# Forget gate finished first, and two scans over triples in an LSTM step

## The diff under test

The triples of the first scan are, for each batch column, (0, tanh i, g) as factors and (1, 1, forget) as addends, so that the running value goes 1, 1 + tanh i, (1 + tanh i) * g + forget, and the last is the cell. Those of the second are (0, tanh o, tanh c) as factors and (-H_SCALE, -H_SCALE, high part) as subtrahends, so that it goes H_SCALE, H_SCALE * (1 + tanh o), and then that times tanh c, less the high part: the low part. The gate f has a PSUM bank of its own, and its four products come first among those that a step finishes; `forget` is made from it by itself. In the encoder i, g and o share a bank and one signal, in the decoder o has its own. Half of the cell is made for the next step by an instruction of its own. The encoder no longer makes the full state in each step, the decoder makes it behind the high part. The diff also makes the semaphores of `layer_norm` shared ones that count on, with the same instructions; that part is left out here.

```diff
-class Stream:
...
+class ScanStream:
...
+        self.cell_by = sb("cell_by", [P, B, 3])
+        self.cell_add = sb("cell_add", [P, B, 3])
+        self.cell = sb("cell", [P, B, 3])
+        self.c_half = sb("c_half", [P, B])
+        self.out_by = sb("out_by", [P, B, 3])
+        self.out_sub = sb("out_sub", [P, B, 3], F16)
+        self.out_rest = sb("out_rest", [P, B, 3], F16)
...
-        self.z_ifg = [ctx.enter_context(nc.psum_tensor(f"z_ifg{i}{tag}", [P, BANK], F32)) for i in range(2)]
-        self.z_o = [ctx.enter_context(nc.psum_tensor(f"z_o{i}{tag}", [P, BANK], F32)) for i in range(2)]
+        self.z_f = banks("z_f")
+        self.z_ig = banks("z_ig")
+        self.z_o = self.z_ig if shared else banks("z_o")
...
-        self.ifg_ready = sem("ifg_ready")
+        self.f_ready = sem("f_ready")
         self.o_ready = sem("o_ready")
+        self.ig_ready = self.o_ready if shared else sem("ig_ready")
...
-    def slot(self, k):
-
-        return GROUP - 1 - k % GROUP if self.reverse else k % GROUP
-
-    def z_ifg_of(self, k):
-        s = self.slot(k)
-        return self.z_ifg[k // GROUP % 2][:, s * 3 * B:(s + 1) * 3 * B]
-
-    def z_o_of(self, k):
-        s = self.slot(k)
-        return self.z_o[k // GROUP % 2][:, s * B:(s + 1) * B]
+    def columns(self, g):
+
+        if g == 1:
+            return self.z_f, B, 0
+        if g == 3:
+            return (self.z_ig, 3 * B, 2 * B) if self.shared else (self.z_o, B, 0)
+        return self.z_ig, (3 if self.shared else 2) * B, g // 2 * B
+
+    def z_of(self, k, g, width=B):
+        bank, pitch, at = self.columns(g)
+        s = GROUP - 1 - k % GROUP if self.reverse else k % GROUP
+        return bank[k // GROUP % 2][:, s * pitch + at:s * pitch + at + width]
+
+    def z_group(self, group, g, gates=1):
+
+        bank, pitch, at = self.columns(g)
+        z = bank[group % 2][:, 0:GROUP * pitch].rearrange("p (t n) -> p t n", t=GROUP)
+        return z[:, :, at:at + gates * B]
 
     def clear(self, dve):
 
-        dve.memset(self.gates[:, :], 0.0)
-        dve.memset(self.prods[:, :], 0.0)
-        dve.memset(self.out_gate[:, :], 0.0)
+        dve.memset(self.cell_by[:, :, :], 0.0)
+        dve.memset(self.cell_add[:, :, :], 1.0)
+        dve.memset(self.c_half[:, :], 0.0).then_inc(self.half_done, 1)
+        dve.memset(self.out_sub[:, :, :], -H_SCALE)
         dve.memset(self.out_scaled[:, :], 0.0).then_inc(self.scaled_done, 1)
-        dve.memset(self.tanh_c[:, :], 0.0).then_inc(self.tanh_done, 1)
-
+        dve.memset(self.out_by[:, :, :], 0.0).then_inc(self.tanh_done, 1)
 
 
     def pe_step(self, pe, U, t, k):
-        ifg, o = self.z_ifg_of(k), self.z_o_of(k)
+        i_out, f, g_out, o = (self.z_of(k, g) for g in range(GATES))
+        high, low = self.out_sub[:, :, 2], self.out_rest[:, :, 2]
 
         def product(out, g, part, h, last):
-            return pe.matmul(out, U[part][:, g * H:(g + 1) * H], h[:, :], start=False, stop=last,
-                             skip_group_check=True)
+            return pe.matmul(out, U[part][:, g * H:(g + 1) * H], h, start=False, stop=last, skip_group_check=True)
 
         pe.wait_ge(self.hi_ready, t + 1)
-        for g in range(3):
-            for part in (2, 1, 0):
-                product(ifg[:, g * B:(g + 1) * B], g, part, self.h_hi, False)
-        product(o, 3, 2, self.h_hi, False)
+        for out, g, parts in ((f, 1, (2, 1, 0)), (i_out, 0, (2, 1, 0)), (g_out, 2, (2, 1))):
+            for part in parts:
+                product(out, g, part, high, False)
         pe.wait_ge(self.lo_ready, t + 1)
-        for g in range(3):
-            ins = product(ifg[:, g * B:(g + 1) * B], g, 0, self.h_lo, True)
-        ins.then_inc(self.ifg_ready, 1)
-        for part in (1, 0):
-            product(o, 3, part, self.h_hi, False)
-        ins = product(o, 3, 0, self.h_lo, True)
-        ins.then_inc(self.o_ready, 1)
-
+        product(f, 1, 0, low, True).then_inc(self.f_ready, 1)
+        product(g_out, 2, 0, high, False)
+        product(i_out, 0, 0, low, True)
+        ins = product(g_out, 2, 0, low, True)
+        if not self.shared:
+            ins.then_inc(self.ig_ready, 1)
+        for part in (2, 1, 0):
+            product(o, 3, part, high, False)
+        product(o, 3, 0, low, True).then_inc(self.o_ready, 1)
 
 
     def act_step(self, act, t, k):
-        act.wait_ge(self.ifg_ready, t + 1)
-        act.activation(self.gates[:, 0:3 * B], self.z_ifg_of(k), ACT.Tanh,
-                       scale=1.0 / Z_SCALE).then_inc(self.gates_done, 1)
-        act.wait_ge(self.o_ready, t + 1)
-        act.activation(self.out_gate[:, :], self.z_o_of(k), ACT.Tanh, scale=1.0 / Z_SCALE).then_inc(self.o_done, 1)
-        act.wait_ge(self.c_done, t + 1)
-        act.activation(self.tanh_c[:, :], self.gates[:, 3 * B:4 * B], ACT.Tanh, scale=0.5)\
-           .then_inc(self.tanh_done, 1)
-
-
-
-    def dve_prods(self, dve, t):
-        dve.wait_ge(self.gates_done, t + 1)
-        dve.scalar_tensor_tensor(self.prods[:, :], self.gates[:, 0:2 * B], 1.0, self.gates[:, 2 * B:4 * B],
-                                 ALU.add, ALU.mult).then_inc(self.prods_done, 1)
+        act.wait_ge(self.f_ready, t + 1)
+        act.activation(self.forget[:, :], self.z_of(k, 1), ACT.Tanh, scale=1.0 / Z_SCALE)\
+           .then_inc(self.f_done, 1)
+        act.wait_ge(self.ig_ready, t + 1)
+        act.activation(self.cell_by[:, :, 1:3].rearrange("p b g -> p g b"),
+                       self.z_of(k, 0, 2 * B).rearrange("p (g b) -> p g b", b=B), ACT.Tanh,
+                       scale=1.0 / Z_SCALE).then_inc(self.ig_done, 1)
+        if not self.shared:
+            act.wait_ge(self.o_ready, t + 1)
+        act.activation(self.out_by[:, :, 1], self.z_of(k, 3), ACT.Tanh, scale=1.0 / Z_SCALE)\
+           .then_inc(self.o_done, 1)
+        act.wait_ge(self.cell_done, t + 1)
+        act.activation(self.out_by[:, :, 2], self.cell[:, :, 2], ACT.Tanh, scale=0.5).then_inc(self.tanh_done, 1)
+
+
+    def dve_forget(self, dve, t):
+        dve.wait_ge(self.f_done, t + 1)
+        dve.wait_ge(self.half_done, t + 1)
+        dve.scalar_tensor_tensor(self.cell_add[:, :, 2], self.forget[:, :], 1.0, self.c_half[:, :],
+                                 ALU.add, ALU.mult).then_inc(self.forgot, 1)
 
     def dve_cell(self, dve, t):
-        dve.wait_ge(self.prods_done, t + 1)
-        dve.scalar_tensor_tensor(self.gates[:, 3 * B:4 * B], self.prods[:, B:2 * B], 0.5, self.prods[:, 0:B],
-                                 ALU.mult, ALU.add).then_inc(self.c_done, 1)
+
+        dve.wait_ge(self.forgot, t + 1)
+        dve.wait_ge(self.ig_done, t + 1)
+        dve.tensor_tensor_scan(self.cell[:, :, :].rearrange("p b k -> p (b k)"),
+                               self.cell_by[:, :, :].rearrange("p b k -> p (b k)"),
+                               self.cell_add[:, :, :].rearrange("p b k -> p (b k)"), 0.0, ALU.mult, ALU.add)\
+           .then_inc(self.cell_done, 1)
 
     def dve_out(self, dve, t):
         dve.wait_ge(self.o_done, t + 1)
-        dve.tensor_scalar(self.out_scaled[:, :], self.out_gate[:, :], 1.0, H_SCALE, ALU.add, ALU.mult)\
+        dve.tensor_scalar(self.out_scaled[:, :], self.out_by[:, :, 1], 1.0, H_SCALE, ALU.add, ALU.mult)\
            .then_inc(self.scaled_done, 1)
 
-    def dve_state(self, dve, t, full=None):
-
-        full = self.h_full[:, :] if full is None else full
+    def dve_half(self, dve, t):
+        dve.wait_ge(self.cell_done, t + 1)
+        dve.tensor_scalar(self.c_half[:, :], self.cell[:, :, 2], 0.5, None, ALU.mult).then_inc(self.half_done, 1)
+
+    def dve_state(self, dve, t):
         dve.wait_ge(self.tanh_done, t + 2)
         dve.wait_ge(self.scaled_done, t + 2)
-        dve.tensor_tensor(self.h_hi[:, :], self.out_scaled[:, :], self.tanh_c[:, :], ALU.mult)\
+        dve.tensor_tensor(self.out_sub[:, :, 2], self.out_scaled[:, :], self.out_by[:, :, 2], ALU.mult)\
            .then_inc(self.hi_ready, 1)
-        dve.tensor_tensor(full, self.out_scaled[:, :], self.tanh_c[:, :], ALU.mult).then_inc(self.full_done, 1)
-
-    def dve_low(self, dve, t, full=None):
-
-        full = self.h_full[:, :] if full is None else full
-        dve.wait_ge(self.full_done, t + 2)
-        dve.tensor_tensor(self.h_lo[:, :], full, self.h_hi[:, :], ALU.subtract).then_inc(self.lo_ready, 1)
+
+    def dve_full(self, dve, full):
+        dve.tensor_tensor(full, self.out_scaled[:, :], self.out_by[:, :, 2], ALU.mult).then_inc(self.full_done, 1)
+
+    def dve_low(self, dve, t):
+
+        dve.wait_ge(self.hi_ready, t + 2)
+        dve.tensor_tensor_scan(self.out_rest[:, :, :].rearrange("p b k -> p (b k)"),
+                               self.out_by[:, :, :].rearrange("p b k -> p (b k)"),
+                               self.out_sub[:, :, :].rearrange("p b k -> p (b k)"), 0.0, ALU.mult, ALU.subtract)\
+           .then_inc(self.lo_ready, 1)
...
@@ -727,7 +759,7 @@
                     last_third(b - 1)
             last_third(B - 1)
 
```

(124 more changed lines are left out.)

## What the kernel has to compute

```python
def step(carry, xw):
    h, c = carry
    z = xw + h @ U
    i, f, g, o = jnp.split(z, 4, axis=-1)
    i = jax.nn.sigmoid(i)
    f = jax.nn.sigmoid(f)
    g = jnp.tanh(g)
    o = jax.nn.sigmoid(o)
    c = f * c + i * g
    h = o * jnp.tanh(c)
    return ((h, c), h)
...
h_fwd = _lstm(x @ Wf + bf, Uf, reverse=False)
h_bwd = _lstm(x @ Wb + bb, Ub, reverse=True)
latent = jnp.concatenate([h_fwd, h_bwd], axis=-1)
rep = jnp.broadcast_to(latent[:, None, :], (x.shape[0], x.shape[1], 2 * H))
dec = _lstm(rep @ Wd + bd, Ud, return_sequences=True)
return dec @ Wo + bo
```

## Baseline

| what | value |
|---|---|
| median time of 3 runs | 4652.97 us |
| profiled execution: its time | 4661.3 us |
| profiled execution: its span in the trace | 4659.6 us |
| TensorE (PE) busy | 3019.0 us, 65% |
| VectorE (DVE) busy | 2700.2 us, 58% |
| ScalarE (ACT) busy | 1687.0 us, 36% |
| time steps of a stream | 1101 |

### Profiler output for the unedited kernel

How to read it: one execution, slowest core, us unless ns; L and a number is a source line. 1 busy time by engine, 2 the same in 40 slices (tenths; PEclk the granted TensorE clock), 3 DMA queues, 4 the chain that set the end, 5 groups by cost and what they waited for, 6 DMA issues and landing times. The chain is left out here.

```text
span 4659.6 us, 178669 instructions
## 1 busy us (share of the span) xinstructions
PE 3019.0 (65%) x65505; PEld 2470.5 (53%) x65507; DVE 2700.2 (58%) x20738; ACT 1687.0 (36%) x10194; POOL 310.1 (7%) x662
## 2 busy tenths in 40 slices
PE   7969999999999999984444444444444444266386
PEld 3358888888888888873333333333333334166232
DVE  1267777777777777774555555555555555411287
ACT  1055555555555555552222222222222221011043
POOL 5000000000000000000000000000000000444300
PEclk8755555555555555555555555555555555555586
DMA  2010000000000000002000000000000000032000
GB/s 67 0 78 0 0 0 0 0 0 0 0 0 0 0 0 0 0 1 37 0 0 0 0 0 0 0 0 0 0 0 0 0 0 2 14 72 58 13 0 11
DMA packets 77975, 41.25 MB, mean 9 GB/s; under 512 B 64928, under 2 KB 72160, under 8 KB 76896
## 3 DMA queue, kind: packets, MB, share of 16 engines
q1 hardware_dynamic: 55361, 31.38, 2.5%
q10 hardware_dynamic: 17952, 4.46, 0.4%
q0 software_dynamic: 4608, 4.73, 0.4%
HBM read 23.60 MB, written 16.95 MB: 9 GB/s over the span
## 5 line engine op out<-in xcount | busy, mean ns | idle before, releaser
L461 PE MATMUL z_ifg_dec<-h_hi_dec,U 128*128 128x4 f16 x9909 | 441.6, 168 | 1062.6 <-DVE h_hi_dec L512 1062.6
L461 PEld LDWEIGHTS z_ifg_dec<-h_hi_dec,U 128*128 128x128 bf16 (+1 forms) x9909 | 350.4, 106 | 1169.2 <-DVE h_hi_dec L512 1169.2
L494 DVE SCALAR_TENSOR_TENSOR prods_dec<-gates_dec 128x8 f32<-128x8 f32 x1101 | 183.9, 167 | 601.2 <-ACT gates_dec L482 601.2
L482 ACT ACTIVATE gates_dec<-z_ifg_dec 128x12 f32<-128x12 f32 x1101 | 198.2, 180 | 885.5 <-PE z_ifg_dec L461 885.5
L461 PE MATMUL z_ifg_fwd<-h_hi_fwd,U 128*128 128x4 f16 x9909 | 442.1, 168 | 99.4 <-DVE h_hi_fwd L512 0.2
L461 PE MATMUL z_ifg_bwd<-h_hi_bwd,U 128*128 128x4 f16 x9909 | 440.6, 168 | 53.3 <-issue 2.0
L461 PEld LDWEIGHTS z_ifg_fwd<-h_hi_fwd,U 128*128 128x128 bf16 (+1 forms) x9909 | 351.7, 106 | 174.8 <-DVE h_hi_fwd L512 174.7
L461 PEld LDWEIGHTS z_ifg_bwd<-h_hi_bwd,U 128*128 128x128 bf16 (+1 forms) x9909 | 349.4, 105 | 143.8 <-DVE h_hi_bwd L512 106.6
L487 ACT ACTIVATE tanh_c_fwd<-gates_fwd 128x4 f32<-128x4 f32 x1101 | 226.5, 206 | 393.8 <-DVE gates_fwd L499 393.8
L487 ACT ACTIVATE tanh_c_bwd<-gates_bwd 128x4 f32<-128x4 f32 x1101 | 226.3, 206 | 393.3 <-DVE gates_bwd L499 393.3
L487 ACT ACTIVATE tanh_c_dec<-gates_dec 128x4 f32<-128x4 f32 x1101 | 225.9, 205 | 390.7 <-DVE gates_dec L499 390.7
(11 more groups left out here) (350 smaller groups left out, 9045.3 us busy)
## 6 DMA issues: line engine op xcount, KB each, us to landing
raw<-slots SPq DMA_DIRECT2D x68, 128.0 KB, 2.3
slots<-zeros SPq DMA_DIRECT2D x8, 1024.0 KB, 10.6
answers<-res ACTq DMA_DIRECT2D x34, 128.0 KB, 2.1
gamma<-in_L_tok_d_gamma_batched SPq DMA_DIRECT2D x8, 512.0 KB, 8.2
expert_w<-in_L_ffn_W SPq DMA_DIRECT2D x1, 2048.0 KB
slots<-XN,slot POOLq DMA_INDIRECT x72, 2.1
got<-answers,slot POOLq DMA_INDIRECT x72, 2.4
out_h<-R SPq DMA_DIRECT2D x4, 256.0 KB
```

What stands on the lines that cost most here:

```text
L461: return pe.matmul(out, U[part][:, g * H:(g + 1) * H], h[:, :], start=False, stop=last, skip_group_check=True)
L482: act.activation(self.gates[:, 0:3 * B], self.z_ifg_of(k), ACT.Tanh, scale=1.0 / Z_SCALE).then_inc(self.gates_done, 1)
L494: dve.scalar_tensor_tensor(self.prods[:, :], self.gates[:, 0:2 * B], 1.0, self.gates[:, 2 * B:4 * B], ALU.add, ALU.mult).then_inc(self.pro ...
```

## Timing with the edit

The kernel now needs 3.0% more time.

The changed kernel takes 4791.16 us (median of 4 runs, 4787.26 to 4796.77) against 4653.33 us (median of 4) for the kernel before: a ratio of 1.0297, 95% interval 1.0279 to 1.0315. It is 3% slower, where 168 us less was forecast.

A forecast was written before the change was run, and what follows sets the result against it. The prediction took encoder and decoder as chains of 1101 dependent steps, not bound by one engine's work. Savings of 105 us in the decoder and 65 us in the encoder, 4653 - 170, gave 4485 us, range 4400 to 4600.

The forecast's parts named there:

- The decoder would save 0.095 us a step, 105 us.: Decoder step: the cell's tanh starts at 1.29 us rather than 1.38, saving about 0.095 us per step, 105 us.
- A scan of 12 elements would take 0.18 us.: VectorE scan of 12 elements: 0.18 us, estimated from 0.16 and 0.17 us for 4 and 8 elements.
- i and g, also in the encoder, where they wait for all 16 products ..., come no later.: Tanh of i and g, near 0.85 us in the encoder, comes no later than needed for the cell's scan near 1.07.
- The encoder would save 0.06 us a step, 65 us.: Encoder, same chain as decoder: saves 0.06 us per step, 65 us; TensorE, busy 367 of 400 us, delays more steps.
- The strongest way to the other side: Scan's large fixed price, twice a step: 0.28 us, each stage losing some 0.09 us per step, about 4840 us; slower 0.14.

## Review

### Why the prediction was wrong

The forecast was 4485 us; the changed kernel took 4791 us. The term that failed is the encoder's: the forecast had it save 65 us, and it lost 229 (1816.4 to 2045.2 us). The forecast took a stage for a chain of 1101 equal steps, and so put at nothing, without a reason, what the branch back of the loop costs. The main cause lies there, outside the chain of a step: the change makes VectorE's code for the encoder's 16-step loop 64 instructions longer, 307 in place of 243, and as it happens to lie in the program it takes four blocks of 128 instructions instead of three. So the code is fetched again in every pass (five packets of 8192 bytes in each, where no pass had one before), and VectorE stands still for 3.3 us at the branch back, with shorter stops of 0.4 and 0.2 us behind. With 121 one-column memsets at the start of VectorE's program, which only move the code so that both loops lie over three blocks, the same kernel took 4551.28 us, where the kernel before took 4660.48 beside it: 240 us less than without the memsets, and that is what the stops cost. That they come with the place of the code and not with the scans is shown by the kernel before: with 98 memsets ahead of it, and nothing of the change, it took 4812.64 us, its decoder stopping in every pass of its 32-step loop.

Point by point:

- **The decoder would save 0.095 us a step, 105 us.** Right in mechanism, a little large: 1782.1 to 1688.8 us, 93 us, 0.085 us a step. The start times in a step came within 0.01 us of the forecast.
- **A scan of 12 elements would take 0.18 us.** Right: 0.183 us. The Trainium skill, "DVE: opcode table, instruction layouts, handler registers and perf-mode slots", section 6 (Datapath and trigger behaviour), says that this scan runs at half throughput. The trace fits that and doesn't show it: a plain instruction took 0.163 us for 4 elements and 0.167 for 8, so 0.001 us an element (an estimate from two rows), and the 0.183 for 12 of the scan are 16 such times more than for 8, as two for each element would make them; but plain instructions of 4 elements alone lie between 0.150 and 0.171 us here.
- **"i and g, also in the encoder, where they wait for all 16 products ..., come no later."** Wrong, and this is the step of the sum that failed within the encoder's steps: that the tanh of i and g stays off the path, though it waits for o's products there. It did start near 0.85 us, but the cell's scan starts 0.10 us after it ends, where a link of 0.03, as from f's tanh to forget, would have been in time. Without stops the encoder's cell scan starts 1.14 us after the high part in place of 1.07, and its steps take 1.60 us in place of 1.53. Giving the decoder, which has no second stream, the same shared bank and signal turned its 1.53 us into 1.60 and cost 73 us; so it isn't the two streams getting in each other's way. Where the link gets longer, the trace of the run with 121 memsets shows: VectorE waits for i and g in a wait instruction of its own ahead of the scan, which comes through 0.037 us after the tanh's end, and the scan starts 0.065 us after that (medians of the forward stream). That the second wait costs the 0.065 us is read from these times; a kernel with that wait on the scan itself was not run, nor was one with a signal of their own for i and g in the encoder, where ScalarE would read their bank while o's products are still written to it.
- **The encoder would save 0.06 us a step, 65 us.** Mis-sized: free of stops it took 1800.1 us against 1816.4, 16 us or 0.015 us a step. The median step went from 1.618 to 1.600 us, which is what the decoder's 0.085 us less the 0.067 us of the later scan leaves; for the forecast's own reason to take less than in the decoder, a busy TensorE that delays steps, this leaves no room.
- **The strongest way to the other side was a scan with a large fixed price (0.28 us in place of 0.18).** Not what happened, though its 4840 us is near the measured time: the right side for the wrong reason, refuted by the 0.183 us.

The sum of the misses: 240 us of stops, 65 - 16 = 49 in the encoder's steps, 105 - 93 = 12 in the decoder's, 301 together; forecast and result lie 306 us apart.

What the forecast left out could have been asked. The encoder has six work instructions of VectorE per step and stream before and after, so by them alone its code doesn't grow; it grows by the waits, and a second signal for forget and for the cell stands in the diff. Longer bodies have fewer free places: by the rule of three blocks, of 128 places that a block's edge can have, the decoder's 267 instructions before lie over four blocks at 10, the encoder's 307 after at 50, the decoder's 363 after at 106.

### What to carry to other kernels

A loop's body that grows can cost microseconds in every pass (here 64 instructions more, about 3.5 us): count all instructions of each engine in it, waits and register operations too, and look for a stop without a releaser at the branch back and for growth of the instruction queue. Before such a change is judged, move its code by some dozens of instructions, or make the body short enough to fit at any place (by the fit here, at most 257 instructions); otherwise one measures where the code happens to lie. And where two signals are merged into one, the later one has to be compared with the chain by a measured link, not an assumed one.

### What the runs showed of the hardware

VectorE's code came in packets of 8192 bytes, 128 instructions: stops stood 128 or 256 instructions apart. A loop over three such blocks ran without a fetch (bodies of 243 to 363 instructions), one over four was fetched again in every pass, five packets each, even when only the final branch (1 instruction) lay in the fourth. The stop at the branch back took 2.9 to 5.2 us in the mean, longest where the first block held a single instruction; where the first block held 9 or 13 instructions, a second stop of 1.4 or 1.3 us followed at its end. The packets fit that: with 160 memsets ahead, the first two of a pass of the encoder's loop start 1.00 and 3.41 us behind the branch, VectorE's first instruction at 2.78 us (which packet holds which block is not recorded). That three blocks are held is a fit to eighteen loops, one pair of them forecast; why a loop over four blocks takes five packets, and how the store works, was not seen.

A wait instruction of its own ahead of a scan put 0.065 us between the signal and the scan's start (the tanh of i and g in the encoder without stops; read from the start times, not tried apart).

The Trainium skill, "Runtime: NRT & Kernel Launch", section "Instruction fetch mechanics", says that a taken branch whose target isn't in the current window of two pages forces a fetch before execution goes on. The stops at the branch agree. The pages it gives, blocks of 16 KiB (256 instructions) and a store of two, do not: by them the decoder with 64 memsets ahead would have stayed free, and it stopped 33 times for about 3 us; so would the encoder with 160, and it stopped 67 times for 2.9 us. Blocks of 8 KB with three held fit all the runs here, and the measurement decides.
